# A graph network of four layers: part of the edge columns scattered by GpSimd, and other turns between the stretches

### What is the reference?

```python
src, dst = sorted_by_dst(edges)          # 100,000 each
x = layernorm(x + gat8(x))               # weights by edge, 8 heads, sum of rows[src] by dst
x = layernorm(x + sage(sage(x)))         # mean of rows[src] by dst, twice
x = layernorm(x + out_gat(heads_gat(x))) # sum of rows[dst] by src: 8 heads of 64, then one head
x = layernorm(x + gat4(x))               # softmax by dst, 4 heads
```

### What was edited?

Columns 512 to 799 no longer go through matmuls. VectorE makes an 8-byte record for each of their edges and the row where it belongs; GpSimd writes them, one column of 125 partitions a time, into a cleared table in HBM by indirect DMA; the table is loaded back and joined to the decoded sums by a bitwise or. The other 512 columns run in 7 + 25 turns of 16 columns. The bound of the scores is taken before the columns. Between stretches: the accumulator is cleared half by ScalarE and half by VectorE; the slots' buffer is shared by all stretches, and a stretch loads the first slots of the next; three kinds of stores wait block by block instead of for all seven; the nodes' loads are issued ahead of the weights'; and the decoding of `HalfBuild` stands in between steps of the last batch.

```diff
-CB = 32
-LOOP_A, LOOP_B = 12, 13
+CB = 16
+LOOP_A, LOOP_B = 7, 25
+COUNTS = NB // LOOP_A
+SUMMED = CB * (LOOP_A + LOOP_B)
+EP = N_EDGES // EC
@@ decode_slots
     settled(dve.tensor_copy(low_i, ps_low))
+    if more is not None:
+        dve.tensor_tensor(high_i, high_i, more[:, :, 0], ALU.bitwise_or)
+        settled(dve.tensor_tensor(low_i, low_i, more[:, :, 1], ALU.bitwise_or))
@@ prologue, sync
+                sp.wait_ge(m.zeroed, 1)
+                for start in range(0, 2 * WAYS[0].TILES, EC // 2):
+                    n = min(EC // 2, 2 * WAYS[0].TILES - start)
+                    sp.dma_start(m.scatter.rearrange("(p t) k -> p (t k)", p=P)[:, start:start + n],
+                                 zero[:].bitcast(I32)[:, 0:n]).then_inc(m.cleared, 16)
...
+                sp.wait_ge(m.ordered, 2)
+                sp.wait_ge(m.scattered, 16 * (EC - SUMMED))
+                sp.dma_start(scattered, m.scatter.rearrange("(p h t) k -> p h t k", p=P, h=2)).then_inc(m.scatter_in, 16)
...
                 sp.wait_ge(m.slots_stored, 32)
+                load_first_slots(sp, m, 0)
@@ prologue, gpsimd
                 pool.partition_all_reduce(top_all[:], top[:], P, RMAX).then_inc(m.from_pool, 1)
+                pool.wait_ge(m.cleared, 16 * -(-4 * WAYS[0].TILES // EC))
+                pool.sem_inc(m.pool_passed, 1)
+                pool.wait_ge(m.recorded, 1)
+                pool.sem_inc(m.pool_passed, 1)
+                for c in range(EC - SUMMED):
+                    pool.indirect_dma_start(
+                        m.scatter, bass.IndirectOffsetOnAxis(ap=record_rows[0:EP, c:c + 1], axis=0),
+                        records[0:EP, c, :], None).then_inc(m.scattered, 16)
@@ prologue, vector
                 tiles_and_lanes(0)
+                rows_of_records()
                 tables_of_groups(0, ps_y[0], ps_x)
+                bound_scores()
...
                 def totals(i):
                     before = chain.value
-                    for j in range(4):
...
-                        step(count_members(1, 4 * i + j, j))
-                        yield
+                    for j in range(COUNTS):
...
+                        step(dve.tensor_scalar(junk[j % 4][:], blk[1][:], m.iota_row[:, bass.ds(COUNTS * i + j, 1)], 0.0,
+                                               ALU.is_equal, ALU.add, accum_out=total[1][:, bass.ds(COUNTS * i + j, 1)]))
+                        if j % 2 == 1:
+                            yield
...
                 def ranks(i):
-                    for k in range(2):
-                        yield from rank_two(1, 4 * i + 2 * k)
+                    yield from rank_two(1, 2 * i)
...
                 for h in range(2):
-                    decode_slots(dve, settled, slots[:, h, :, :], high_i[:, h, :], low_i[:, h, :],
-                                 sums[0][h][:, 0:HALF[0]], sums[1][h][:, 0:HALF[0]]).then_inc(m.slots_made, 1)
+                    dve.wait_ge(m.scatter_in, 16)
+                    settled(decode_slots(dve, settled, slots[:, h, :, :], high_i, low_i,
+                                         sums[0][h][:, 0:HALF[0]], sums[1][h][:, 0:HALF[0]], scattered[:, h, :, :]))
+                    dve.memset(m.mark[:], 0.0).then_inc(m.slots_made, 1)
@@ edge_phase
+                if weights:
+                    for n in range(NR):
+                        load_nodes(n, n)
                 if node is not None:
                     node.start_sp(sp)
...
+                last_steps = iter(()) if node is None else node.sp(BATCHES - 1)
+                next(last_steps, None)
                 if build is not None:
                     half.store(sp)
+                if then is not None:
+
+                    sp.wait_ge(m.summed, g0 + W.GROUPS)
+                    load_first_slots(sp, m, then)
+                rest_of(last_steps)
                 if node is not None:
-                    rest_of(node.sp(BATCHES - 1))
                     node.end_sp(sp)
...
+                half_acc = NN // 2 * summed_cols
+                act.activation(m.acc[:, half_acc:NN * summed_cols], wide(m.ones[:, 0:1], [P, NN * summed_cols - half_acc]), ACT.Copy, scale=0.0).then_inc(m.acc_cleared, 1)
...
-                dve.wait_ge(m.vec_step, step_of(dve.memset(m.acc[:, 0:NN * summed_cols], 0.0)))
+                dve.wait_ge(m.vec_step, step_of(dve.memset(m.acc[:, 0:NN // 2 * summed_cols], 0.0)))
+                dve.wait_ge(m.acc_cleared, at["cleared"] + 1)
...
+                last_steps = iter(()) if node is None else node.dve(BATCHES - 1)
                 if build is not None:
+                    for _ in range(node.means_by + 1):
+                        next(last_steps, None)
                     half.decode(dve, step_of)
@@ stores of a batch (heads, one head, and the table after one head)
+    def store_taken(self, sp, blks, tile, table, which, b, product=0):
+
+
+        p = self.p(b, product)
+        for k, blk in enumerate(blks):
+            sp.wait_ge(self.m.step_taken, p + k + 1)
+            sp.dma_start(blocks_of(table)[:, bass.ds(blk, 1), :].rearrange("p b w -> p (b w)"), tile[:, k, :]).then_inc(self.m.step_out[which], 16)
...
-        self.store_rows(sp, blks, self.st["rows"], self.m.T[4], 0, b)
+        self.store_taken(sp, blks, self.st["rows"], self.m.T[4], 0, b)
```

More of the change, by code:

```diff
@@ L187, in part_of, with decode_slots @@
     return lanes[:, k, :].bitcast(F16).rearrange("p (n k) -> p n k", k=2)[:, :, 1 - part]
-def decode_slots(dve, settled, slots, high_i, low_i, ps_high, ps_low):
+def decode_slots(dve, settled, slots, high_i, low_i, ps_high, ps_low, more=None):
     dve.tensor_scalar(high_i, ps_high, 1.0, -1.0, ALU.max, ALU.add)
     settled(dve.tensor_copy(low_i, ps_low))
+    if more is not None:
+        dve.tensor_tensor(high_i, high_i, more[:, :, 0], ALU.bitwise_or)
+        settled(dve.tensor_tensor(low_i, low_i, more[:, :, 1], ALU.bitwise_or))
     settled(dve.tensor_scalar(slots[:, :, 1], low_i, 2 * P - 1, 2 * P - 1, ALU.bitwise_and, ALU.bitwise_xor))
@@ L353, in prologue @@
         col_i = sb("col_i", [P, 1], I32)
-        ends = [spare.take([EC], I32) for k in range(2)]
+        ends_home = spare.take([2 * WAYS[0].TILES], I32)
+        ends = [ends_home[:, k * EC:(k + 1) * EC] for k in range(2)]
         work_i = [spare.take([EC], I32) for k in range(3)]
@@ L362, in prologue @@
         total = [sb(f"total{k}", [P, NB]) for k in range(2)]
-        small_i = sb("small_i", [P, NB], I32)
-        row_key = sb("row_key", [P, NB])
+        small_i = spare.take([NB], I32)
+        row_key = spare.take([NB])
         col_key = sb("col_key", [P, 1])
@@ L369, in prologue @@
         col_end = [sb(f"col_end{k}", [P, 1]) for k in range(2)]
-        row_size = sb("row_size", [P, NB])
-        sooner = sb("sooner", [P, NB])
+        row_size = spare.take([NB])
+        sooner = spare.take([NB])
         later = [sb(f"later{k}", [P, NB]) for k in range(2)]
@@ L381, in prologue @@
         near = sb("near", [P, 2, 4, P], BF16)
-        high_i = spare.take([2, HALF[0]], I32)
-        low_i = spare.take([2, HALF[0]], I32)
+        high_i = spare.take([HALF[0]], I32)
+        low_i = spare.take([HALF[0]], I32)
         slots = spare.take([2, HALF[0], 2], I32)
+        scattered = ends_home.rearrange("p (h t k) -> p h t k", h=2, k=2)
+        records = spare.take([EC - SUMMED, 2], I32)
+        record_rows = spare.take([EC - SUMMED], I32)
         dummies = [(spare.take([w]), feat, heads, score) for w, feat, heads, score in (
@@ L590, in codes @@
                     settled(dve.tensor_scalar(work_i[1][:], work_i[2][:], 2, None, ALU.logical_shift_right))
+                    if way == 0:
+                        dve.tensor_copy(records[:, :, 0], work_i[1][:, SUMMED:EC])
+                        dve.tensor_copy(records[:, :, 1], work_i[0][:, SUMMED:EC])
                     dve.tensor_copy(halves16[:, :, 0], work_i[0][:])
@@ L670, in tiles_and_lanes, with rows_of_records, bound_scores @@
                     dve.wait_ge(m.placed, way + 1)
+                def rows_of_records():
+                    tile, neg_lane = m.edge[0].tile[:, SUMMED:EC], m.edge[0].neg_lane[:, SUMMED:EC]
+                    dve.scalar_tensor_tensor(record_rows, neg_lane, -float(WAYS[0].TILES), tile, ALU.mult, ALU.add).then_inc(m.recorded, 1)
+                    dve.wait_ge(m.recorded, 1)
+                def bound_scores():
+                    dve.wait_ge(m.p0_taken, NN)
+                    dve.tensor_reduce(top[:], m.sall[0][:].rearrange("p b h -> p h b"), AX_X, ALU.max).then_inc(m.for_pool, 1)
+                    dve.wait_ge(m.from_pool, 1)
+                    settled(dve.tensor_tensor(both[:], top_all[:, 0:8], top_all[:, 8:16], ALU.add))
+                    settled(dve.tensor_reduce(one[:, 0:1], both[:], AX_X, ALU.max))
+                    settled(dve.scalar_tensor_tensor(one[:, 1:2], one[:, 0:1], SLOPE, one[:, 0:1], ALU.mult, ALU.max))
+                    settled(dve.tensor_scalar(m.neg_bound[:], one[:, 1:2], -1.0, None, ALU.mult))
```

(85 more changed lines are left out.)

### Where does the old version spend its time?

The page is one execution under the profiler, slowest core; times in us unless marked ns, Lnnn a source line. Parts: engine busy times, 40 slices in busy tenths (PEclk is TensorE's granted clock), DMA queues, the critical chain, the costliest instruction groups (busy, mean ns, idle before and its releaser), DMA issues. The chain is left out here.

```text
span 8553.5 us, 149057 instructions
## 1 busy us (share of the span) xinstructions
PE 6322.4 (74%) x30117; PEld 4058.8 (47%) x30118; DVE 6168.9 (72%) x16891; ACT 4033.4 (47%) x11281; POOL 5121.9 (60%) x5097
## 2 busy tenths in 40 slices
PE   3799788786577785788885878878467666577786
PEld 2344455554355553555552334434355555455554
DVE  9679777676677774777775888888556665578887
ACT  1689544443556562555551434444244454344443
POOL 0000477772477774777772766667377777477775
PEclk6899777777899997999997988998777777677676
DMA  2000355554344444444444766667455556455555
GB/s 73 0 0 0 94 134 135 134 135 81 93 117 116 117 112 90 112 126 132 116 120 112 206 187 189 191 191 191 92 139 149 148 147 131 103 140 146 135 146 109
DMA packets 709652, 1046.25 MB, mean 122 GB/s; under 512 B 293740, under 2 KB 509804, under 8 KB 708844
## 3 DMA queue, kind: packets, MB, share of 16 engines
q0 software_dynamic: 272384, 792.16, 36.1%
q1 hardware_dynamic: 436460, 245.33, 11.3%
HBM read 968.81 MB, written 68.16 MB: 121 GB/s over the span
## 5 line engine op out<-in xcount | busy, mean ns | idle before, releaser
L944 POOL DMA_INDIRECT rows<-table,slots x5088 | 5119.6, 1006 | 2347.0 <-issue 1462.6
L1055 PE MATMUL ps_sum<-rows,onehot 128*128 128x256 f32 (+3 forms) x10176 | 3662.2, 510 | 797.1 <-DVE acc L1168 287.8
L1055 PEld LDWEIGHTS ps_sum<-rows,onehot 128*128 128x128 f32 x10176 | 2204.5, 230 | 1740.5 <-issue 900.0
L1168 DVE TENSOR_TENSOR acc<-acc,ps_sum 128x256 f32 (+3 forms) x4208 | 1878.9, 447 | 933.6 <-PE ps_sum L1055 414.7
L1034 PE MATMUL ps_own<-sall,turned 128*128 x7776 | 581.9, 172 | 622.3 <-DVE turned L1127 613.9
L1034 PEld LDWEIGHTS ps_own<-sall,turned 128*128 128x128 bf16 x7776 | 474.1, 99 | 1026.0 <-issue 924.7
L984 ACT ACTIVATE apart<-iota_row,slots 128x128 f32<-128x128 f32 x2544 | 807.6, 388 | 52.7 <-DMA slots<-slots_by_dst 27.9
L970 ACT ACTIVATE raw<-score 128x32 f32<-128x32 f32 (+1 forms) x440 | 96.5, 219 | 1459.7 <-DVE score L1145 1459.6
L279 PE MATMUL ps_part_half<-tiles_half,lanes_half 128*128 128x440 f16 x3200 | 698.5, 364 | 55.2 <-DVE tiles_half L162 53.1
L170 ACT ACTIVATE dist_half<-iota_row,neg_lane_by_src 128x128 f32<-128x128 f32 x1600 | 510.8, 390 | 440.3 <-PE ps_part_half L279 399.7
L1158 DVE TENSOR_TENSOR rows<-rows 128x256 f32<-128x256 f32 x1664 | 695.3, 418 | 5.9 <-issue 3.8
(11 more groups left out here) (334 smaller groups left out, 5875.6 us busy)
## 6 DMA issues: line engine op xcount, KB each, us to landing
rows<-table,slots POOLq DMA_INDIRECT x5088
near<-nodes_by_src SPq DMA_DIRECT2D x440, 128.0 KB
near<-nodes_by_dst SPq DMA_DIRECT2D x416, 128.0 KB
acc<-table SPq DMA_DIRECT2D x147, 128.0 KB
slots<-slots_by_dst SPq DMA_DIRECT2D x832, 4.0 KB
table<-rows_sage_out SPq DMA_DIRECT2D x49, 260.0 KB
x<-acc SPq DMA_DIRECT2D x98, 128.0 KB
acc<-x SPq DMA_DIRECT2D x98, 128.0 KB
```

Of the source, the lines that this page charges most:

```text
L944: pool.indirect_dma_start(rows[:, u % R, j, :], None, T, bass.IndirectOffsetOnAxis(ap=slots[:, u % S, j, 0:1], axis=0)).then_inc(m.gathere ...
L1055: last = pe.matmul(ps_sum[(GC * u + q) % SUMS][:, 0:summed_cols], onehot[:, u % RO, G * q + j, :], rows[:, u % R, G * q + j, 0:summed_cols ...
L1168: dve.tensor_tensor(place, place, ps_sum[(GC * u + q) % SUMS][:, 0:summed_cols].rearrange("p (b w) -> p b w", b=1), ALU.add).then_inc(m.ad ...
```

### What were the times without the change?

| what | before |
|---|---|
| median of 3 runs | 8569.7 us (8567.18 to 8573.44) |
| profiled execution, its own time | 8555.34 us |
| its span | 8553.5 us |
| PE / DVE / ACT / POOL busy, share of the span | 74% / 72% / 47% / 60% |
| columns' matmuls of the prologue, first to last start | 265.5 to 907.2 us |
| first gather of the first stretch | 929.2 us |

### Did it help?

New time over old: 0.9741, so faster.

The changed kernel takes 8346.3 us (median of 4 runs, 8341.9 to 8362.6) against 8571.6 us for the kernel before (4 runs): a ratio of 0.9741, with a 95% interval of 0.9724 to 0.9758, or 222 us less (207 to 237). The forecast was 8300 us, with a range of 8225 to 8400.

A forecast was written before the change was run, and what follows sets the result against it. The prediction took TensorE to set the pace in the prologue's columns, with VectorE slower in the shortened first half. It summed 8570 - 213 (prologue) - 60 (stretch starts) to about 8297 us, predicting 8300 us, range 8225 to 8400 us.

The forecast's parts named there:

- The first half of the columns: Prologue: 96 groups (301 us) shrink to seven turns, VectorE the slower side, 13.5 us a turn, 95 us in all.
- So I expect them to be hidden: Prologue: 288 GpSimd scatters at a gather's pace need 360 us, inside the roughly 425 us that the columns last.
- about 314 us: Prologue's second half of columns: keeps 100 of 104 groups and all its ranking, so 326 us become about 314 us.
- The give-back of about 5 us for the records and the longer decode: Prologue: a longer decode and extra record work give back about 5 us; moving the score bound is about even.
- The sum of the prologue: Whole prologue: about 218 us saved on the columns, about 5 us given back, 213 us in the sum.
- About 10 us at each of six starts: 60 us: Between stretches: block-by-block stores, slots already loaded and half the clearing on ScalarE save 60 us, an estimate.
- The strongest counter-case: Prologue: scatters beside busy VectorE take 2.45 us each, 706 us, 281 beyond the columns; decode waits, giving 8580 us.

### Why was the prediction right in the main, and where it was wrong?

**The main cause.** The kernel became 222 us faster mainly because 288 of 800 edge columns left the matmul path of the prologue and are written by GpSimd instead, in one indirect DMA (a scatter) per column: the columns end 199 us earlier (907.2 to 708.5 us) and the first gather comes 156 us earlier (929.2 to 772.9 us). With the old prologue put back under the new stretches the kernel was 71 us faster than before (ratio 0.9917, 0.9900 to 0.9933), so about 150 us belong to the prologue and the remainder to the stretches. The forecast saving was 273 us, 213 of them in the prologue: what is missing is missing there.

**The first half of the columns: right.** The forecast took VectorE for the slower side there and gave seven turns 95 us. From the first tile build to the end of the last count they took 92.7 us (267.6 to 360.3 us). That the number came so near is in part luck: with the scatters left out the same turns took 88.0 us, so a forecast that was 7 us too high met a slowing of 5 us that it did not have.

**"So I expect them to be hidden": the step that failed.** The forecast expected the scatters to end before the columns. It gave each scatter the pace of a gather, 1.25 us, and so 360 us for all, less than the columns last. They took 1.68 us each, 483 us, from 265 to 748 us. VectorE was done with the columns at 708 us and waited 45.7 us for the table of scattered records. Of that pace only a part is the scatter's own: the 24 that started after the columns had ended took 1.19 us each, plus 0.30 us between two. The 264 beside the columns took 1.33 us on average and up to 2.66 us. After every 39th scatter, besides, the next starts after 2.2 to 2.4 us of idle time. Of the 123 us beyond the forecast, 288 x 0.24 = 69 us are thus the longer scatter itself (1.19 us against 0.95 us for a gather), about 38 us its slowing beside the columns, and about 14 us the seven pauses. At the undisturbed pace all 288 would still take about 443 us, an estimate from these figures, and end near 708 us, later than the columns end without scatters (684.1 us): they would not have been hidden without any slowing either. The wait was tested directly: with one turn of 16 columns given back to the matmuls, and 272 scatters, the scatters ended 26 us earlier and the kernel ran at a ratio of 0.9704 instead of 0.9741, 32 us less, though the matmuls had grown.

**The second half "about 314 us": mis-sized by some 20 us.** The forecast kept TensorE's pace of 3.14 us per group of four columns. The kernel after took 335.5 us from the first to the last matmul of that half, 3.36 us per group, at 235 to 243 matmuls in 50 us, and VectorE was the one that was busy throughout. The scatters did that: with all of them left out, in the same turns, TensorE was back at 255 matmuls per 50 us, this half took 317.7 us, and the columns ended at 684.1 us, 24 us sooner, 18 of them by this half. What became slower was the tile build, 0.475 us instead of 0.427 us without scatters; the scans kept their 1.88 us. So the cost of work on GpSimd was charged twice: once as its own duration, and once on VectorE, which the forecast had seen to be nearly always busy.

The Trainium skill, on the page "SBUF — State Buffer" in the section "SBUF: two separate sides", says that VectorE and GpSimd share one pair of ports to SBUF, that whichever starts first, a VectorE instruction in certain modes or a GpSimd instruction, holds the pair to its end while the other blocks, and that a DMA issued by GpSimd has its descriptors made on the GpSimd cores, which cannot write them while they are locked out. By that rule both engines slow each other, and in that the trace agrees: tile builds grow to at most 0.805 us with scatters against 0.439 us without, and scatters from 1.19 to at most 2.66 us. No tile build grew by as much as a whole scatter takes. That it is this port and nothing else that they share, no run here isolates.

**The give-back of about 5 us for the records and the longer decode: about 2 us.** The columns' first matmul starts 3.9 us later (265.5 to 269.4 us), since the bound of the scores and the record rows now stand ahead of it. The way from the decode's first instruction to the first gather became 2 us shorter (21.5 to 19.4 us): the decode is longer, the bound is gone and the slots are already loaded.

**The sum of the prologue.** Forecast were 213 us: 218 from the columns less 5. Measured were 199 us by the columns' end, less 45 for the wait, plus 2 saved behind it: 156 us.

**"About 10 us at each of six starts: 60 us": right as a sum.** The two profiles give 54 us, the run with the old prologue 71 us (57 to 86). Nearly all of the 54 us lie where the forecast had them: from a stretch's last gather to the next one's first, the five pauses behind the first stretch are 5, 13, 12, 14 and 10 us shorter (631 to 577 us in all; the sixth start, that of the first stretch, is counted with the prologue), while gathering within the stretches took 6926 us before and 6923 us after. The single changes were one lump in the forecast, and their shares stay unsettled. The stores taken block by block are worth 4 us at one start, and undoing them left the ratio at 0.9741. With the clearing by VectorE alone the kernel came out 15 us slower and with the slots loaded at each start 29 us slower, both with intervals that reach that of the kernel after; the pauses themselves grew by 12 us in the latter. What is shown is the local wait: the first gather of the one-head stretch starts 0.7 us after the stretch's first work with loads ahead and 7.6 us after it without.

**The strongest counter-case had the right mechanism and too high a price.** It said that scatters beside a busy VectorE could take 2.45 us each, a price that no row of the kernel before gave, and let the decode wait. They took 1.68 us, which left a wait of 45 us and not of 281, and part of that was their own longer duration and not VectorE.

### What carries over to other kernels?

Work that moves to an idle engine is hidden only at the pace that it has beside its new neighbours: take the pace from a stretch with the same neighbour, and charge the neighbour too, above all when the trace shows it busy for 47 of 50 us. When two engines share one job by a split, look at which of them is waited for at the join: here a wait of 45 us said that the split gave GpSimd too much, and one turn moved back brought the first gather 26 us and the whole kernel 32 us more. A wait removed at a stretch's start has to be measured by the end of the stretch: the first gather of one stretch came 7 us sooner after its first work with the loads ahead, and what of that reached the end could not be told from the whole time.

### What did the runs show of the hardware that was not expected?

- An indirect write of 125 records of 8 bytes kept GpSimd busy for 1.19 us at its best, longer than the gathers of rows of a kilobyte and more (0.95 us at their usual), while the DMA engines were busy for 7% of the time and packets under way in 9 us of the 50 us from 450 us on: few bytes did not make it cheap, and the DMA engines did not set its pace.
- Beside the scatters only some of VectorE's operations became longer: tile builds in f16 (0.427 to 0.475 us on average), but not the scans (1.88 us in both).
- One scatter in 39 (seven of 288) started after an idle time of 2.2 to 2.4 us instead of 0.30 us; what ended that time the profile doesn't show.
